# Splitting the experts' weights during the second cross attention, with the expert loops written out

## The chip, the cores and the metric

One NeuronCore of a Trainium2 chip runs the whole program. The metric is device time in microseconds (us) of one execution; before the change the median of three runs was 761.79 us (761.37 to 762.28). Four engines matter: TensorE (PE in the rows, its weight loads PEld), VectorE (DVE), ScalarE (ACT) and GpSimd (POOL). SP, the sync engine, issues the DMAs.

## The reference

A two-layer decoder on 1024 tokens of width 128 in float32: local attention, a cross attention against a context of 6404 rows, a frequency filter, causal attention with 16 heads, a second cross attention against the same context, and a mixture of eight experts. Cut to the parts that the change touches:

```python
x = x + _L0_ffn_ref(_layernorm(x), ...)            # a linear layer after a norm
x = x + _L1_attn_ref(_layernorm(x), ...)           # causal attention
x = x + _L1_xattn_ref(_layernorm(x), ctx_1024, W, b)
x = x + _L1_ffn_ref(_layernorm(x), ...)

def _L1_xattn_ref(ix, iother, W, b):
    ex, eother = ix @ W.T + b, iother @ W.T + b
    attn = softmax(ex @ eother.T)                  # 1024 x 6404
    return attn @ iother

def _L1_ffn_ref(x, W1, b1, W2, b2, gate_W, shared_W, ...):
    probs = softmax(flat @ gate_W); topk_w, topk_idx = top_k(probs, 2)
    combine = (one_hot(topk_idx, 8) * topk_w[..., None]).sum(axis=1)
    out = 0.5 * gelu(flat @ shared_W + shared_b)
    for e in range(8):
        h = gelu(flat @ W1[e] + b1[e])             # 128 -> 512
        out = out + combine[:, e:e + 1] * (h @ W2[e] + b2[e])
    return layernorm(out) * gamma + beta
```

## The kernel before

The program is written by hand, engine by engine, as a sequence of blocks. All engines meet at a block's end; inside a block each engine runs its own list in order and waits on semaphores.

**Cross attention** (`attend`, line 704) runs twice. The 1024 queries are four chunks of 256, the keys 26 blocks per chunk, so 104 blocks (`ALL`). For block b PE makes scores, ACT copies them to a ring in SBUF (L849), and DVE takes a running maximum from PSUM (L870; L867 at a chunk's start). At a chunk's end DVE joins the maxima (L875, L879), PE turns them, DVE makes row maxima and diagonals (L885 to L900), and PE spreads them (L823). 34 or 35 steps after its scores, a block is shifted by DVE (L910) and exponentiated by ACT (L841); PE multiplies by the values 38 steps after the scores (`LAG`). In 12 of a chunk's 26 blocks (`SPLIT`, odd ones) the probabilities are first split by POOL into two float16 parts: a copy (L761) and a subtraction (L763); PE then needs both (L793). POOL has nothing else there in the second attention; in the first, `meanwhile` gives it other work ahead of its first block.

**Norm and linear stages.** `norm_stage` (line 122) does statistics on DVE, an inverse root on POOL (L196, one for each half of the tokens), the scaling on DVE (L164), transposes on PE (L224) and a copy on ACT (L233). `pool_after` is run by POOL after its second root. `clear_keys` (L1009) is such a step: a memset of half of a 128x8192-word area, in the norm ahead of the first layer's linear stage for the second half. `linear_stage` has eight products on PE (L576), a bias on DVE from PSUM (L584) and an addition on DVE (L595). POOL is idle in it.

**Experts.** The last large block computes the gate, the shared layer and eight experts. An expert's two weight matrices (W1 and W2, 128x512 words each in SBUF) are split by POOL (`split_expert`, line 1427) in three instructions on 128x1024: a scaling by 64 in place (L1436), the rounded high part (L1440) and the rest (L1442). Experts 0 and 1 are loaded in the norm stage ahead and split at the block's start; then POOL adds a row to X (L1487), and a loop of three rounds (`Fori`) loads and splits experts 2 to 7, two a round, into the two slots of `WH` and `WL`. Before the high part is written, POOL waits until PE has read the slot's old weights. The other engines run the same loop: a unit k is one expert and one half of the tokens, 16 in all, four a round. In a unit PE makes four hidden products of 512 columns (three matmuls each, L1511 to L1513), ACT takes Gelu from PSUM (L1586, L1589), DVE rounds and subtracts (L1676, L1679, L1682), PE makes the outputs (48 matmuls of 128 columns), and DVE accumulates (L1690). PE runs the hidden part of unit k ahead of the output part of unit k - 1.

The gate is a chain of small instructions on DVE (L1614 to L1653) on tiles of 64 and 512 elements; those from L1629 to L1641 and L1653 are tensor_tensor with both inputs in SBUF. After it DVE does the rounding of unit 0. On PE the turn of the combination (L1498) stands behind the hidden parts of units 0 and 1 and waits for the chain's end; the output of unit 0 stands behind that.

Of the kernel before, what the change touches and what calls it, by code (L numbers as in the profile page):

```python
# [13 lines left out]
P = 128  # L14
TOKENS = 1024
TT = TOKENS // P
HALF = 512
# [30 lines left out]
def decoder_kernel(nc, a, out):  # L48


    with ExitStack() as ctx:
# [652 lines left out]
        def attend(finish, meanwhile=None):  # L704
# [43 lines left out]
            with nc.Block() as block:  # L748
                @block.gpsimd
                def _(pool):  # L750
                    if meanwhile is not None:
                        meanwhile(pool)
                    for b in range(ALL):
                        if is_split(b):
# [8 lines left out]
                            pool.tensor_tensor(low, slot(b), high, ALU.subtract).then_inc(s_pl, 1)  # L763

# [289 lines left out]
        norm_stage(X, XN, 1e-5, pool_after=lambda pool: clear_keys(pool, 1))  # L1054
        linear_stage(MIX[:, :], R["L0_ffn_bias"], False)
# [336 lines left out]
        B1S = work(7208, 2, HC)  # L1392
# [17 lines left out]
        WH, WL = (half_words(at, 4 * HIDDEN).rearrange("p (s w h) -> p s w h", s=2, w=2) for at in (10816, 11840))  # L1410
# [7 lines left out]
        def load_expert(sp, e, k):  # L1418

            s = s_wa if k == 0 else s_wb  # L1420
            sp.dma_start(RAW[:, k, 0, :], a["L1_ffn_W1"][bass.ds(e, 1), :, :].rearrange("e d h -> d (e h)")
                         ).then_inc(s, 16)
            sp.dma_start(RAW[:, k, 1, :].rearrange("p (c d) -> p c d", d=P),
                         a["L1_ffn_W2"][bass.ds(e, 1), :, :].rearrange("e (c p) d -> p (e c) d", p=P)
                         ).then_inc(s, 16)

        def split_expert(pool, i, k, free=None):

            e = i * 2 + k
            def by(k):  # L1430

                return FACTORS[:, k:k + 1].unsqueeze(2).broadcast_to([P, 2, HIDDEN])

            raw, high, low = RAW[:, k, :, :], WH[:, k, :, :], WL[:, k, :, :]
            pool.wait_ge(s_wa if k == 0 else s_wb, 32 * i + 32)
            pool.tensor_tensor(raw, raw, by(1), ALU.mult).then_inc(s_ws, 1)  # L1436
            if free is not None:
                free()
            pool.wait_ge(s_ws, e + 1)
            pool.tensor_tensor(high, raw, by(0), ALU.mult).then_inc(s_wh, 1)  # L1440
            pool.wait_ge(s_wh, e + 1)
            pool.tensor_tensor(low, raw, high, ALU.subtract).then_inc(s_wl, 1)  # L1442
# [5 lines left out]
        def load_gate_and_first(sp):  # L1448
# [4 lines left out]
            load_expert(sp, 0, 0)  # L1453
            sp.dma_start(B1, a["b1_cols"]).then_inc(s_b1, 16)
            load_expert(sp, 1, 1)
# [4 lines left out]
        attend(add_out)  # L1460
# [4 lines left out]
        s_ai, s_bc, s_hd, s_h, s_hg, s_hh, s_hl, s_y, s_acc = (sem(n) for n in (  # L1465
            "accumulator_started", "expert_biases_set", "expert_rounded", "expert_hidden", "expert_gelu",
# [298 lines left out]
```

## Time and profile before

| what | us |
|---|---|
| median of three runs | 761.79 |
| the profiled execution, its own time | 761.32 |
| its span, first to last instruction | 759.6 |
| around the span (start and end) | 1.7 |
| second cross attention, first scores to last division | 461.7 to 623.5 |
| norm ahead of the experts | 623.8 to 629.9 |
| experts' block, to the last accumulation | 630.1 to 749.7 |
| last norm and store | 750.0 to 759.6 |

The rows below come from one profiled execution. An instruction's row has its start, its duration, engine, line, operation, output and inputs, shapes, and how many merged instructions it stands for; in brackets the idle time of the engine just ahead of it and what ended that. Durations of merged instructions are from the first start to the last end.

### The profile page before, as it was taken

The page shows a single profiled execution, that of the slowest core. Times are in us where ns is not written, and L with a number is a line of the kernel's source. Part 1 is how long each engine was busy: PE and PEld are TensorE (multiplying, and loading weights), DVE is VectorE, ACT ScalarE, POOL GpSimd, SP SyncE. Part 2 cuts the span into 40 slices and gives each one's busy share as a digit, 9 for nine tenths or more (in the row PEclk, how much of TensorE's full clock was granted, in tenths as well). Part 3 has the DMA queues.
Part 4 walks back from the last instruction along what each step waited for, and adds up shares of the span by engine and source line. Part 5 has one row for each costly group of instructions (what it writes and reads, how often), then busy time and mean ns, then how long its engine had stood idle before and what let it go on. Part 6 is the DMA issues. An engine that isn't in the chain of part 4 may idle for free. (4 is left out here: it accounts for less than half of the span.)

```text
span 759.6 us, 14820 instructions
## 1 busy us (share of the span) xinstructions
PE 639.3 (84%) x5564; PEld 470.3 (62%) x5564; DVE 607.7 (80%) x1230; ACT 445.8 (59%) x714; POOL 327.6 (43%) x362
## 2 busy tenths in 40 slices
PE   2686989999999266789999869899999978698993
PEld 1475779999988133223333247799999875565663
DVE  4875799999993849898886156999999947899997
ACT  1626679788874014146667617788888735265551
POOL 2581716555587610121112310165555868165631
PEclk9869999999999559799999989999999996799997
DMA  7200000000000000000000000000000003011000
GB/s 245 72 1 2 1 1 2 3 1 2 1 2 1 0 1 0 0 1 1 1 1 1 1 1 1 1 2 2 2 2 2 1 4 104 9 29 56 28 0 28
DMA packets 9369, 11.64 MB, mean 15 GB/s; under 512 B 972, under 2 KB 7256, under 8 KB 9304
## 3 DMA queue, kind: packets, MB, share of 16 engines
q1 hardware_dynamic: 9160, 10.78, 4.7%
q8 instruction: 40, 0.66, 0.4%
q14 instruction: 25, 0.20, 0.1%
q10 hardware_dynamic: 144, 0.01, 0.0%
HBM read 10.26 MB, written 0.52 MB: 14 GB/s over the span
## 5 line engine op out<-in xcount | busy, mean ns | idle before, releaser
L841 ACT ACTIVATE BIG<-BIG,PBIAS 128x512 f32<-128x512 f32 x208 | 141.7, 708 | 28.3 <-DVE BIG L910 28.0
L870 DVE TENSOR_TENSOR RM<-PS,RM 128x512 f32<-128x512 f32 x192 | 128.1, 677 | 14.5 <-ACT BIG L849 10.9
L849 ACT ACTIVATE BIG<-PS 128x512 f32<-128x512 f32 x208 | 120.8, 582 | 23.1 <-PE PS L777 15.8
L910 DVE TENSOR_TENSOR BIG<-BIG,PS 128x512 f32<-128x512 f32 x200 | 131.0, 676 | 0.0
L761 POOL CAST BIG<-BIG 128x512 f16<-128x512 f32 x96 | 58.6, 611 | 137.0 <-ACT BIG L841 133.2
L763 POOL TENSOR_TENSOR BIG<-BIG 128x512 f16<-128x512 f32 x96 | 111.8, 1164 | 7.7
L775 PE MATMUL PS<-QH,CT 128*128 128x256 f16 (+1 forms) x408 | 112.0, 274 | 1.6 <-PEq L645 1.0
L776 PE MATMUL PS<-QL,CT 128*128 128x256 f16 (+1 forms) x408 | 112.0, 275 | 0.0
L777 PE MATMUL PS<-QH,CT 128*128 128x256 f16 (+1 forms) x408 | 111.9, 274 | 0.0
L805 PE MATMUL PS<-VN,BIG 128*128 128x129 f32 x832 | 111.9, 277 | 0.0
L1273 ACT ACTIVATE BIG<-PS 128x1024 f32<-128x1024 f32 (+3 forms) x96 | 73.3, 812 | 64.2 <-PE PS L1219 64.2
L1307 DVE TENSOR_REDUCE MXC<-PS 128x4 f32<-128x512 f32 x144 | 90.4, 684 | 21.1 <-PE PS L1207 20.9
L805 PEld LDWEIGHTS PS<-VN,BIG 128*128 128x128 f32 x832 | 101.2, 191 | 1.1
L1511 PE MATMUL PS<-BIG 128*128 128x128 f16 (+1 forms) x320 | 69.9, 256 | 11.2 <-DVE BIG L1682 8.5
L793 PE MATMUL PS<-VN,BIG 128*128 128x129 f16 x384 | 70.4, 219 | 4.8 <-POOL BIG L763 4.2
L795 PE MATMUL PS<-VN,BIG 128*128 128x128 f16 x384 | 70.5, 220 | 0.0
L797 PE MATMUL PS<-VN,BIG 128*128 128x129 f16 x384 | 70.2, 218 | 0.0
L1512 PE MATMUL PS<-BIG 128*128 128x128 f16 (+1 forms) x320 | 70.2, 256 | 0.0
L1586 ACT ACTIVATE BIG<-PS,BIG 128x512 f32<-128x512 f32 x64 | 42.5, 701 | 46.4 <-PE PS L1513 46.4
L1513 PE MATMUL PS<-BIG 128*128 128x128 f16 (+1 forms) x320 | 69.4, 255 | 0.0
L1207 PE MATMUL PS<-BIG 128*128 128x512 f16 x144 | 50.4, 402 | 2.1 <-DVE MXC L1307 1.8
L196 POOL TENSOR_TENSOR RS<-VE,NEGHALF 128x4 f32<-128x4 f32 x20 | 20.5, 1025 | 72.7 <-DVE VE L159 72.7
(233 smaller groups left out, 1217.7 us busy)
## 6 DMA issues: line engine op xcount, KB each, us to landing
BIG<-in_L_ffn_W SPq DMA_DIRECT2D x16, 256.0 KB, 3.1
VN<-in_ctx SPq DMA_DIRECT2D x1, 3200.0 KB
SQUARES<-in_squares SPq DMA_DIRECT2D x1, 960.0 KB, 5.3
ROWS_ALL<-in_rows SPq DMA_DIRECT2D x1, 576.0 KB, 6.4
X<-in_x SPq DMA_DIRECT2D x1, 512.0 KB, 4.4
SQUARES<-in_squares SPq DMA_DIRECT2D x1, 512.0 KB, 5.1
out<-X SPq DMA_DIRECT2D x2, 256.0 KB, 2.4
BF_ALL<-in_bf_squares SPq DMA_DIRECT2D x1, 96.0 KB, 5.1
```

Source lines behind the costliest of these rows:

```text
L763: pool.tensor_tensor(low, slot(b), high, ALU.subtract).then_inc(s_pl, 1)
L775: pe.matmul(o, CTH[:, keys], QH[:, qs], start=True, stop=False)
L776: pe.matmul(o, CTH[:, keys], QL[:, qs], start=False, stop=False)
L777: mm = pe.matmul(o, CTL[:, keys], QH[:, qs], start=False, stop=True)
L795: pe.matmul(o[:, 0:P], high[:, own], v[:, 1, 0:P], start=False, stop=False, skip_group_check=True)
L805: mm = pe.matmul(PS[:, OUT_BANK[c % 2], t * QW:t * QW + P + 1], slot(b)[:, k * QW + t * P:k * QW + (t + 1) * P], v, start=(j == 0 and k == ...
L841: act.activation(slot(b), slot(b), ACT.Exp, bias=PBIAS[0:rows_of(chunk(b)[1]), :]).then_inc(s_pr, 1)
L849: act.activation(slot(b), score_bank(b), ACT.Copy).then_inc(s_scc, 1)
L870: dve.tensor_tensor(r, score_bank(b), r, ALU.max).then_inc(s_ring, 1)
L910: dve.tensor_tensor(s2, s2, m.unsqueeze(1).broadcast_to([P, 2, QW]), ALU.subtract).then_inc(s_sub, 1)
L1273: act.activation(PB[:, n % PBS, 2 * pair:2 * pair + 2, 0:width], PS[:, 2 * pair:2 * pair + 2, 0:width], ACT.Exp, scale=float(HD) ** -0.5). ...
L1307: dve.tensor_reduce(MXC[:, maxima_home(lot), t % HT, :, k], PS[:, BANK[j], :].rearrange("p (i q) -> p i q", q=P), AX.X, ALU.max).then_inc( ...
```

## The change

- `attend` takes two more arguments: `loads`, run by SP during the block, and `between`, run by POOL at every block whose probabilities aren't split.
- In the second attention SP loads experts 0 to 5 (0 and 1 at once, each later one when the expert two before it is split, since they alternate between two areas, `NAT` and `XT`). POOL sets `FACTORS`, then splits experts 0 to 2 ahead of its first block of probabilities. Experts 3 to 5 are split in 18 pieces, one at each even block from 38 to 72.
- A piece is one of three instructions on 128x512: scaling, high part, rest. The high part is now a copy (tensor_copy) where it was a product by 1. Six experts therefore have places of their own (`EXPERT_HOMES`).
- Experts 6 and 7 are loaded in the norm stage and split at the start of the experts' block, in six instructions each, followed by the addition to X. Nothing of POOL's follows.
- The loops over rounds on PE, ACT and DVE are written out by Python; the loop's SP and POOL parts are gone. ACT reads the hidden bias directly, and its copy of it (L1577) is gone.
- The second memset of `clear_keys` moves from the norm stage into the linear stage behind it.

```diff
-        def attend(finish, meanwhile=None):
+        def attend(finish, meanwhile=None, loads=None, between=None):
...
+                if loads is not None:
+                    block.sync(loads)
...
+                        elif between is not None:
+                            between(pool, b)
...
-        norm_stage(X, XN, 1e-5, pool_after=lambda pool: clear_keys(pool, 1))
-        linear_stage(MIX[:, :], R["L0_ffn_bias"], False)
+        norm_stage(X, XN, 1e-5)
+        linear_stage(MIX[:, :], R["L0_ffn_bias"], False, meanwhile=lambda pool: clear_keys(pool, 1))
...
+        EARLY_EXPERTS, FIRST_EXPERTS = 6, 3
+        UNUSED_SQUARES = SQUARES[:, 1:17, :].rearrange("p k d -> p (k d)")
+        AFTER_RINGS = SLOTS * HALF + HIGHS * HALF // 2
+        EXPERT_HOMES = [OT[:, :], UNUSED_SQUARES[:, 0:1024], UNUSED_SQUARES[:, 1024:2048],
+                        work(AFTER_RINGS, 1024), work(AFTER_RINGS + 1024, 1024), work(AFTER_RINGS + 2048, 1024),
+                        work(10816, 1024), work(11840, 1024)]
+        def expert_parts(e):
+            parts = EXPERT_HOMES[e].bitcast(F16).rearrange("p (k w h) -> p k w h", k=2, w=2)
+            return parts[:, 0, :, :], parts[:, 1, :, :]
+        def expert_raw(e):
+            if e >= EARLY_EXPERTS:
+                return RAW[:, e % 2, :, :]
+            v = NAT[:, :, :].rearrange("p t d -> p (t d)") if e % 2 == 0 else XT[:, :]
+            return v.rearrange("p (w h) -> p w h", w=2)
...
-        def split_expert(pool, i, k, free=None):
...
-            raw, high, low = RAW[:, k, :, :], WH[:, k, :, :], WL[:, k, :, :]
-            pool.wait_ge(s_wa if k == 0 else s_wb, 32 * i + 32)
-            pool.tensor_tensor(raw, raw, by(1), ALU.mult).then_inc(s_ws, 1)
-            if free is not None:
-                free()
-            pool.wait_ge(s_ws, e + 1)
-            pool.tensor_tensor(high, raw, by(0), ALU.mult).then_inc(s_wh, 1)
-            pool.wait_ge(s_wh, e + 1)
-            pool.tensor_tensor(low, raw, high, ALU.subtract).then_inc(s_wl, 1)
...
+        def split_piece(pool, e, w, k):
+            raw, (high, low), m = expert_raw(e)[:, w, :], expert_parts(e), 2 * e + w + 1
+            if k == 0:
+                pool.wait_ge(s_wa if e % 2 == 0 else s_wb, 32 * (e // 2 + 1))
+                pool.tensor_tensor(raw, raw, FACTORS[:, 1:2].broadcast_to([P, HIDDEN]), ALU.mult).then_inc(s_ws, 1)
+            if k == 1:
+                pool.wait_ge(s_ws, m)
+                pool.tensor_copy(high[:, w, :], raw).then_inc(s_wh, 1)
+            if k == 2:
+                pool.wait_ge(s_wh, m)
+                pool.tensor_tensor(low[:, w, :], raw, high[:, w, :], ALU.subtract).then_inc(s_wl, 1)
+        def split_expert(pool, e):
+            for w in range(2):
+                for k in range(3):
+                    split_piece(pool, e, w, k)
+        def experts_between(pool, b):
+            m = b // 2 - LAG // 2
+            if b % 2 == 0 and 0 <= m < 6 * (EARLY_EXPERTS - FIRST_EXPERTS):
+                split_piece(pool, FIRST_EXPERTS + m // 6, m % 6 // 3, m % 3)
+        def early_experts_loaded(sp):
+            for e in range(EARLY_EXPERTS):
+                if e >= 2:
+                    sp.wait_ge(s_wl, 2 * (e - 1))
+                load_expert(sp, e)
+        def early_experts_split(pool):
+            pool.memset(FACTORS[:, 0:1], 1.0).then_inc(s_fs, 1)
+            pool.memset(FACTORS[:, 1:2], WSCALE).then_inc(s_fs, 1)
+            pool.wait_ge(s_fs, 2)
+            for e in range(FIRST_EXPERTS):
+                split_expert(pool, e)
...
-            load_expert(sp, 0, 0)
             sp.dma_start(B1, a["b1_cols"]).then_inc(s_b1, 16)
-            load_expert(sp, 1, 1)
+            for e in range(EARLY_EXPERTS, EXPERTS):
+                load_expert(sp, e)
         norm_stage(X, XN, 1e-5)
         query_stage(W["w1x_t"][:, :], C["L1_xattn_b"][:, 0:1], W["L1_xattn_W"][:, :], C["L1_xattn_b"][:, 0:1])
-        attend(add_out)
+        attend(add_out, early_experts_split, early_experts_loaded, experts_between)
...
-            @block.sync
-            def _(sp):
-                with sp.Fori(1, PAIRS) as i:
-                    for k in range(2):
-                        sp.wait_ge(s_wl, i * 2 + k - 1)
-                        load_expert(sp, i * 2 + k, k)
             @block.gpsimd
             def _(pool):
-                pool.memset(FACTORS[:, 0:1], 1.0).then_inc(s_fs, 1)
-                pool.memset(FACTORS[:, 1:2], WSCALE).then_inc(s_fs, 1)
-                pool.wait_ge(s_fs, 2)
-                split_expert(pool, 0, 0)
-                split_expert(pool, 0, 1)
+                for e in range(EARLY_EXPERTS, EXPERTS):
+                    split_expert(pool, e)
                 pool.tensor_tensor(X[:, :, :], X[:, :, :], over_tokens(R["L1_ffn_beta"]), ALU.add).then_inc(s_pb, 1)
-                with pool.Fori(1, PAIRS) as i:
-                    for k in range(2):
-                        split_expert(pool, i, k, lambda: pool.wait_ge(s_y, HT * (UPP * (i - 1) + 2 * k + 2)))
...
...
-                with pe.Fori(1, PAIRS) as i:
+                for i in range(1, PAIRS):
...
-                        if h == 0:
-                            act.activation(B1S[:, slot, :], B1[:, bass.ds(i * (2 * HC) + slot * HC, HC)],
-                                           ACT.Copy).then_inc(s_bc, 1)
-                            act.wait_ge(s_bc, i * 2 + slot + 1)
...
-                            bias = B1S[:, slot, c:c + 1]
+                            bias = B1[:, (i * 2 + slot) * HC + c:(i * 2 + slot) * HC + c + 1]
...
-                                                 scalar=CMB[:, h * HT + t, bass.ds(i * 2 + slot, 1)], in1=v,
+                                                 scalar=CMB[:, h * HT + t, i * 2 + slot:i * 2 + slot + 1], in1=v,
```

## Rows read from the trace of the kernel before

**Rows 1.** The page's first part: busy time, share and instructions of each engine.

```profile
PE 639.3 (84%) x5564; PEld 470.3 (62%) x5564; DVE 607.7 (80%) x1230; ACT 445.8 (59%) x714; POOL 327.6 (43%) x362
```

**Rows 2.** Windows: stretch, length, busy PE, PEld, DVE, ACT, POOL, granted clock, DMA, GB/s.

```profile
549.00:587.00 38.00, 38.00 (x409) 35.46 (x407) 35.27 (x63) 32.06 (x52) 21.18 (x24) 1.00 0.01 2
...
645.00:648.00 3.00, 0.00 (x0) 0.00 (x0) 2.96 (x2) 1.94 (x5) 3.00 (x2) 1.00 0.41 131
648.00:651.00 3.00, 0.00 (x0) 0.00 (x0) 2.79 (x7) 0.00 (x0) 0.12 (x1) 0.55 0.00 0
...
680.00:710.00 30.00, 26.45 (x298) 18.81 (x297) 30.00 (x47) 17.48 (x33) 19.89 (x9) 1.00 0.12 36
```

**Rows 3.** Timeline of ACT: the first Gelu of units 2, 4, 14 and 15.

```profile
662.00 0.69 ACT L1586 ACTIVATE BIG<-PS,BIG 128x512 f32<-128x512 f32 x1 [15.06 <-PE PS L1513]
...
672.53 0.69 ACT L1586 ACTIVATE BIG<-PS,BIG 128x512 f32<-128x512 f32 x1 [1.62 <-PE PS L1513]
...
735.13 0.69 ACT L1586 ACTIVATE BIG<-PS,BIG 128x512 f32<-128x512 f32 x1 [2.05 <-PE PS L1513]
...
740.40 0.69 ACT L1586 ACTIVATE BIG<-PS,BIG 128x512 f32<-128x512 f32 x1 [1.69 <-PE PS L1513]
```

**Rows 4.** Timelines of DVE and POOL: the same two subtractions without and beside GpSimd.

```profile
676.60 1.28 DVE L1676 TENSOR_TENSOR BIG<-BIG 128x512 f16<-128x512 f32 x2
...
680.71 3.88 DVE L1676 TENSOR_TENSOR BIG<-BIG 128x512 f16<-128x512 f32 x2
...
681.58 2.46 POOL L1442 TENSOR_TENSOR BIG<-BIG 128x1024 f16<-128x1024 f32 x1
```

**Rows 5.** Timeline of POOL, DVE and PE through the gate's chain.

```profile
630.32 1.89 POOL L1436 TENSOR_TENSOR BIG<-BIG,FACTORS 128x1024 f32<-128x1024 f32 x1
...
638.98 1.97 DVE L1629 TENSOR_TENSOR BIG<-BIG 128x64 f32<-128x64 f32 x1
...
640.94 2.12 POOL L1442 TENSOR_TENSOR BIG<-BIG 128x1024 f16<-128x1024 f32 x1
640.98 2.64 DVE L1634 TENSOR_TENSOR BIG<-BIG 128x512 f32<-128x512 f32 x1
...
643.03 2.79 POOL L1487 TENSOR_TENSOR X<-X,ROWS_ALL 128x1024 f32<-128x1024 f32 x1
...
648.70 0.69 DVE L1641 TENSOR_TENSOR BIG<-BIG 128x512 f32<-128x512 f32 x1
...
651.17 1.87 PE L1498 MATMUL PS<-SQUARES,BIG 128*8 128x128 f32 x8 [6.78 <-DVE BIG L1653]
```

**Rows 6.** Timeline: scaling in the norm with the memset, and in the next norm.

```profile
260.39 5.32 DVE L164 TENSOR_SCALAR XN<-X,MV,RS 128x128 f32<-128x128 f32 x8
...
261.54 3.51 POOL L1009 MEMSET BIG<- 128x4096 f32 x1
...
265.19 1.11 PE L224 MATMUL PS<-SQUARES,XN 128*128 128x128 f32 x4 [3.16 <-DVE XN L164]
...
275.75 2.35 DVE L164 TENSOR_SCALAR XN<-X,MV,RS 128x128 f32<-128x128 f32 x8
```

**Rows 7.** Second attention: a line group, timeline rows, and the page's DMA issues.

```profile
L763 POOL TENSOR_TENSOR BIG<-BIG 128x512 f16<-128x512 f32 x96 | 111.8, 1164 | 7.7
...
BIG<-in_L_ffn_W SPq DMA_DIRECT2D x16, 256.0 KB, 3.1
...
480.70 0.42 DVE L879 TENSOR_TENSOR RJ<-RM 128x256 f32<-128x256 f32 x1
...
490.87 0.61 POOL L761 CAST BIG<-BIG 128x512 f16<-128x512 f32 x1 [39.30 <-ACT BIG L841]
...
511.90 0.71 DVE L879 TENSOR_TENSOR RJ<-RM 128x256 f32<-128x256 f32 x1
...
573.82 0.61 POOL L761 CAST BIG<-BIG 128x512 f16<-128x512 f32 x1 [0.71 <-ACT BIG L841]
...
593.07 0.22 PE L793 MATMUL PS<-VN,BIG 128*128 128x129 f16 x1 [1.12 <-POOL BIG L763]
```

More of the change, by code:

```diff
@@ L1391, in decoder_kernel @@
         B1 = work(7168, EXPERTS * HC)
-        B1S = work(7208, 2, HC)
         B2 = work(7232, P)
@@ L1409, in decoder_kernel @@
         XH, XL = half_words(9792, TOKENS), half_words(10304, TOKENS)
-        WH, WL = (half_words(at, 4 * HIDDEN).rearrange("p (s w h) -> p s w h", s=2, w=2) for at in (10816, 11840))
+        EARLY_EXPERTS, FIRST_EXPERTS = 6, 3
[12 more added lines that the diff above has]
+            return v.rearrange("p (w h) -> p w h", w=2)
         HH, HL = (half_words(at, 2 * HC * HALF).rearrange("p (h c q) -> p h c q", h=2, c=HC) for at in (12864, 14912))
@@ L1416, in decoder_kernel, with load_expert @@
         FACTORS = sb("FACTORS", [P, 2])
[L1418 to L1425, printed above, removed]
-        def split_expert(pool, i, k, free=None):
-            e = i * 2 + k
-            def by(k):
-                return FACTORS[:, k:k + 1].unsqueeze(2).broadcast_to([P, 2, HIDDEN])
-            raw, high, low = RAW[:, k, :, :], WH[:, k, :, :], WL[:, k, :, :]
-            pool.wait_ge(s_wa if k == 0 else s_wb, 32 * i + 32)
-            pool.tensor_tensor(raw, raw, by(1), ALU.mult).then_inc(s_ws, 1)
-            if free is not None:
-                free()
-            pool.wait_ge(s_ws, e + 1)
-            pool.tensor_tensor(high, raw, by(0), ALU.mult).then_inc(s_wh, 1)
-            pool.wait_ge(s_wh, e + 1)
-            pool.tensor_tensor(low, raw, high, ALU.subtract).then_inc(s_wl, 1)
+        def load_expert(sp, e):
+            s = s_wa if e % 2 == 0 else s_wb
+            raw = expert_raw(e)
+            sp.dma_start(raw[:, 0, :], a["L1_ffn_W1"][e, :, :]).then_inc(s, 16)
+            sp.dma_start(raw[:, 1, :].rearrange("p (c d) -> p c d", d=P),
+                         a["L1_ffn_W2"][e, :, :].rearrange("(c p) d -> p c d", p=P)).then_inc(s, 16)
@@ L1452, in load_gate_and_first @@
             sp.dma_start(B2[0:EXPERTS, :], a["L1_ffn_b2"]).then_inc(s_gw, 16)
-            load_expert(sp, 0, 0)
             sp.dma_start(B1, a["b1_cols"]).then_inc(s_b1, 16)
-            load_expert(sp, 1, 1)
+            for e in range(EARLY_EXPERTS, EXPERTS):
+                load_expert(sp, e)
         norm_stage(X, XN, 1e-5)
         query_stage(W["w1x_t"][:, :], C["L1_xattn_b"][:, 0:1], W["L1_xattn_W"][:, :], C["L1_xattn_b"][:, 0:1])
-        attend(add_out)
+        attend(add_out, early_experts_split, early_experts_loaded, experts_between)
         norm_stage(X, XN, 1e-5, alongside=load_gate_and_first)
-        s_ai, s_bc, s_hd, s_h, s_hg, s_hh, s_hl, s_y, s_acc = (sem(n) for n in (
-            "accumulator_started", "expert_biases_set", "expert_rounded", "expert_hidden", "expert_gelu",
+        s_ai, s_hd, s_h, s_hg, s_hh, s_hl, s_y, s_acc = (sem(n) for n in (
+            "accumulator_started", "expert_rounded", "expert_hidden", "expert_gelu",
             "expert_gelu_high", "expert_gelu_low", "expert_out", "expert_added"))
@@ L1518, in hidden @@
                     if h == 0:
-                        pe.wait_ge(s_wl, i * 2 + slot + 1)
+                        pe.wait_ge(s_wl, 2 * (i * 2 + slot + 1))
                     for c in range(HC):
@@ L1523, in hidden @@
                         cols = slice(c * P, (c + 1) * P)
-                        product(PS[:, c, :], WH[:, slot, 0, cols], WL[:, slot, 0, cols], XH[:, half], XL[:, half],
+                        high, low = expert_parts(i * 2 + slot)
+                        product(PS[:, c, :], high[:, 0, cols], low[:, 0, cols], XH[:, half], XL[:, half],
                                 True, True).then_inc(s_h, 1)
@@ L1529, in output @@
                     slot, h = k // 2, k % 2
+                    high, low = expert_parts(i * 2 + slot)
                     pe.wait_ge(s_hl, (i * UPP + k + 1) * HC)
@@ L1539, in output @@
                             mm = product(PS[:, 4 + k % 2, mine], HH[:, h, c, mine], HL[:, h, c, mine],
-                                         WH[:, slot, 1, cols], WL[:, slot, 1, cols], c == 0, c == HC - 1)
+                                         high[:, 1, cols], low[:, 1, cols], c == 0, c == HC - 1)
                         mm.then_inc(s_y, 1)
@@ L1600, in _ @@
                 step(0, True)
-                with act.Fori(1, PAIRS) as i:
+                for i in range(1, PAIRS):
                     step(i, False)
@@ L1706, in _ @@
                 step(0, True)
-                with dve.Fori(1, PAIRS) as i:
+                for i in range(1, PAIRS):
                     step(i, False)
```

## The prediction

> **What bounds the kernel now.** I read the page's busy shares first, then windows by stage, then the timeline of the stages that the change touches. PE is busy 84% and DVE 80% of the span, POOL 43% [rows 1]: no engine bounds all of it, so each stage is taken by itself.
>
> In the experts' loop DVE is busy for all of 680 to 710 us, PE for 26.45 of those 30 us [rows 2]: DVE sets the pace. But its busy time is mostly waiting. The same two subtractions take 1.28 us alone and 3.88 us when POOL's split runs beside them; the longer pair ends just as POOL's instruction does (680.71 + 3.88 = 684.59, POOL 681.58 + 2.46 = 684.04, then one subtraction of 0.6) [rows 4]. So a DVE instruction with two SBUF inputs waits out the POOL instruction in progress. Units 2 to 4 without such meetings start 672.53 - 662.00 = 10.53 us apart for two, 5.27 each, and units 14 to 15 also 5.27; units 4 to 14 with them took 735.13 - 672.53 = 62.60 us, 6.26 each [rows 3].
>
> At the block's start the gate's chain suffers the same: 0.69 us alone, 2.64 us beside POOL for the same form, 1.97 us for a tiny one [rows 5]. PE stands idle 6.78 us for its end [rows 5] and finds itself at the lower clock: the granted share falls from 1.00 at 645 to 648 us to 0.55 at 648 to 651 us [rows 2].
>
> In the norm with the memset, eight scalings take 5.32 us where the next norm needs 2.35; PE waits 3.16 us for the second half [rows 6].
>
> In the second attention, 549 to 587 us (one chunk), PE is busy all 38 us, DVE 35.27, POOL 21.18 [rows 2]. POOL has room there; PE doesn't.
>
> **The loop.** Six experts' splits (two in each of three rounds) leave it. DVE's unit falls to about 4.1 us (two subtractions 676.60 to the next unit's at 680.71 [rows 4]), under PE's 5.27. What is late next is PE. Ten units at 5.27 are 52.7 us against 62.60: **-9.9 us**. Bounds: both samples give 5.27, so -9.6 to -10.2 for 0.03 us more or less a unit if PE paces; if a hand-over between engines that DVE now hides added 0.3 us to each, -6.9. The loops' writing out and ACT's lost copy I cost at nothing: units 3 and 4 straddle the loop's entry inside the 10.53 us [rows 3], and ACT isn't the pace (17.48 of 30 us [rows 2]). If that cover failed, two remaining round ends could show a few tenths. The loads of experts 2 to 7 leave SP's queue in the block; nobody waits for them now.
>
> **The gate.** Experts 6 and 7 are still split at the block's start, so the chain isn't freed. Only the pieces are shorter: a scaling of half of 1.89 [rows 5], about 1.0 us, a copy of 0.61 and a rest of 1.16 [rows 7]; with gaps 2.97 us for three, 11.9 for twelve, against 3 instructions of 1.9 to 2.5 us for each expert. I lay them out from 630.1 us, POOL and DVE alternating as the rows do (DVE's 2.64 us ends 0.6 us after POOL's 640.94 + 2.12 = 643.06; POOL's next is then stretched to 2.79 [rows 5]). DVE's first two subtractions push POOL by 1.2 us; the ninth POOL instruction ends at 639.9, so the tiny product ends at 640.0 (640.95 before); then the next three 512-element steps end at 641.6, 642.8 and 644.6, each behind a piece; the fourth, L1641, waits for the addition to X and ends at 647.5 (649.4 before). The chain ends about 649.1 where it ended at 651.1, just ahead of PE's 651.17 [rows 5]: **-2.0 us**. Bounds: 0 (each meeting costs as before) and -5 (POOL is through before the 512-element steps). Expert 0's weights being ready earlier is worth nothing: PE is busy with gate and shared products until 637 us. POOL's later list is empty, so nothing queues behind it.
>
> **The norm.** The second memset leaves the scaling: 5.32 - 2.35 = **-3.0 us**. It goes beside eight products in the linear stage, where POOL has nothing; 3.51 us [rows 6] end before that stage's first DVE instruction with two SBUF inputs, the addition at L595, 4 us after the stage's start. If that cover failed, POOL's next root would come later: 0 to +1 us. I keep -3.0, bounds -2 to -3.1.
>
> **The attention.** POOL has 18 pieces more and 3 experts ahead. The shifts and maxima each have an input in PSUM and run at their usual time beside POOL: DVE's 35.27 us of 38 for 63 instructions [rows 2] contain no wait of that kind. What can be held are the joins, rows and diagonals at a chunk's end (L875 to L900). The trace has it small: L879 takes 0.42 us with POOL idle and 0.71 us beside a copy [rows 7].
>
> *Early experts.* SP issues at the block's start, 461.7 us; a load lands 3.1 us after its issue [rows 7], so POOL starts near 465 us. Expert 2 waits for expert 0's area and its load, which fits under expert 1's split. Three experts are 18 instructions, 18 x 0.99 = 17.8 us: through at about 482 us, 9 us ahead of the first probabilities at 490.87 [rows 7]. But the first joins stand at 480 us (L879 at 480.70 [rows 7]); there POOL was idle. Now they meet the last pieces: half a piece for the one, nearly a whole one for the other, +1.4 us, and everything of the attention follows the joins. Bounds 0 (POOL is through) to +2.3 (two subtractions of 1.16).
>
> *Pieces between.* A split block costs POOL 0.61 + 1.16 and gaps, and leaves 0.71 us idle in a tight place [rows 7]; a chunk has 38 - 21.18 = 16.8 us free [rows 2] for 13 pieces of 0.99, 12.9 us. So it fits, with a lag of up to 0.8 us after a subtraction, and PE shows no idle time in that chunk [rows 2] that would say POOL is already late. The end is different: at 593.07 us PE waits 1.12 us for POOL's part [rows 7], so there a lag counts, and the last pieces (blocks 66 to 72) run just there, as does the join at 587 us. One held join (+0.7) and the last subtraction's lag (+0.8): +1.5 us, bounds 0 to +2.5. Together **+2.9 us**, bounds 0 to +4.8.
>
> The row shows a DVE instruction waiting for POOL [rows 4]. The Trainium skill, "SBUF — State Buffer", section "SBUF: two separate sides", says that DVE and GpSimd share a pair of ports under an exclusive lock held for the whole instruction, taken by DVE instructions in a two-port mode or, against a GpSimd instruction that reads SBUF, with two SBUF inputs. It speaks against this change: work moved under DVE's joins would hold them in full, which is the +2.9 us; went it by L879's 0.29 us in the row alone for each of three joins, the attention would cost about +0.9 and the forecast be 747.5.
>
> **Sum.** -9.9 - 2.0 - 3.0 + 2.9 = -12.0 us. The sum is made against the profiled execution, 761.32 us (span 759.6 and 1.7 around it), 0.5 us under the median of the three runs; I take 749.3 + 0.2 = **749.5 us**.
>
> **Rivals.**
> 1. *The attention hides everything*: POOL is through ahead of 480 us and the lags vanish. For it: 16.8 us of room in a chunk. Against: PE's wait at 593 us. 749.5 - 2.9 = 746.6 us.
> 2. *The clock holds*: the grant fell about 4 us after PE's last work (651.17 - 6.78 = 644.4 us) [rows 2, 5]. If the gate's chain ended before that, PE would keep the higher level, and the first output part, 48 matmuls, would save about 2 us (half of a 5.27 us unit, which at the lower of the two levels takes up to twice as long). It needs -3 us from the chain rather than -2. 749.5 - 1 - 2 = 746.5 us.
> 3. *The loop is not PE's*: with DVE freed, the chain from PE through ACT and DVE back takes 5.6 us. For it: DVE must finish a unit's rounding before the next output. Against: 10.53 us for two [rows 3]. +3.3: 752.8 us.
> 4. *Part of it doesn't do what it says*: the gate's chain meets as many POOL instructions as before, its pieces being more, or the memset still delays the scaling's successor. +2 to +3: 752 us.
> 5. *Slower*: POOL becomes the pace of the attention from block 38 on. Each piece stands ahead of the next split in POOL's list, PE waits for that split, and everything behind waits for PE. If the room were not there when the probabilities come, 18 x 0.99 = 17.8 us would fall on the path, with +1.4 for the joins: 761.5 - 14.9 + 19.2 = 765.8 us. It decides once pieces cost the path over 15 us, that is nearly all their time. Against it: 16.8 us of room and PE's full 38 us [rows 2].
>
> **How the numbers follow.** Forecast 0.56 (749.5, its own range 747.5 to 751.5), rival 1 0.14, rival 2 0.07, rival 3 0.11, rival 4 0.08, rival 5 0.04. The range goes to rivals 1 and 2 below and 3 and 4 above with a term's bound added: 745.5 to 753.5. Faster by over 0.2% (1.5 us, about what a measurement of this kernel can tell from no change): all but rival 5 and a mixture of 3, 4 and a dear attention: 0.94; within 0.2% 0.02; slower 0.04.
>
> **What would show it.** Loop: units 4 to 14 near 5.27 us apart, L1676 at 0.64 us each, PE full. Gate: L1634 and L1635 at 1.2 to 1.8 us, PE's wait at L1498 near 4.8 us. Norm: eight L164 in 2.35 us. Attention: L875 and L879 longer at the first chunk's end, first L761 later by about 1.4 us, POOL near 90% in chunk 1 and 2 with no PE wait, a longer PE wait after the scores end. I am wrong if units still stand over 5.6 us apart, or if PE waits for L763 all through the attention.

## The result, and the profile after

The changed kernel takes **748.78 us** (median of four runs, 748.26 to 749.79) against 761.58 us for the kernel before in the same session: ratio **0.983, 95% interval 0.9815 to 0.985**. The forecast was 749.5 us with a range of 745.5 to 753.5. The profiled execution took 748.69 us with a span of 747.0, 12.6 us under the span of before; the sum had said -12.0.

First come the busy times of the profile's page, then windows in the form of [rows 2].

```profile
PE 637.5 (85%) x5564; PEld 470.8 (63%) x5564; DVE 582.4 (78%) x1230; ACT 444.4 (59%) x706; POOL 316.8 (42%) x386
```

```profile
549.00:587.00 38.00, 37.80 (x412) 35.24 (x409) 35.69 (x63) 31.22 (x51) 32.78 (x37) 1.00 0.05 16
...
645.00:648.00 3.00, 0.17 (x2) 0.15 (x3) 2.83 (x7) 1.21 (x3) 0.49 (x1) 1.00 0.00 0
648.00:651.00 3.00, 0.96 (x10) 0.56 (x9) 3.00 (x7) 0.00 (x0) 0.00 (x0) 0.67 0.00 0
651.00:654.00 3.00, 3.00 (x30) 3.00 (x31) 3.00 (x7) 0.00 (x0) 0.00 (x0) 0.50 0.00 0
654.00:657.00 3.00, 3.00 (x29) 2.90 (x28) 1.15 (x2) 0.00 (x0) 0.00 (x0) 0.69 0.00 0
...
680.00:710.00 30.00, 30.00 (x345) 21.96 (x344) 24.70 (x58) 21.45 (x36) 0.00 (x0) 1.00 0.01 2
```

The loop's window has turned round against [rows 2]: PE is busy for all 30 us and DVE for 24.70 of them, POOL does nothing. In the attention's chunk POOL's busy time went from 21.18 to 32.78 us, and PE stayed at 37.80 of 38. After the gate the granted clock still falls to its lower level (0.50 is 1.2 of 2.4 GHz), somewhat later than in [rows 2].

To see where the 12.6 us went, I cut the last part of the span at instructions that both kernels have: the first statistics (L153) of the norm ahead of the second attention, the first copy of its scores (L872; L867 in the kernel before), L153 of the experts' norm, the first Gelu of unit 2, and L153 of the last norm. After, by the timelines of DVE and ACT:

```profile
444.17 0.87 DVE L153 BATCH_NORM_STATS2 ST<-X 128x6 f32<-128x128 f32 x4 [0.32 <-PEq L1353]
...
623.41 0.87 DVE L153 BATCH_NORM_STATS2 ST<-X 128x6 f32<-128x128 f32 x4 [0.32 <-PEq L748]
...
658.93 0.69 ACT L1610 ACTIVATE BIG<-PS,BIG 128x512 f32<-128x512 f32 x1 [12.72 <-PE PS L1539]
...
727.43 0.69 ACT L1610 ACTIVATE BIG<-PS,BIG 128x512 f32<-128x512 f32 x1 [1.69 <-PE PS L1539]
...
737.07 0.87 DVE ST L153 x4
```

(The last of these is from the chain of waits.) The same cuts in each profiled run, in us:

| kernel | norm and query | attention | gate, to unit 2 | unit 2 to the last norm |
|---|---|---|---|---|
| before | 15.37 | 160.59 | 38.20 | 88.03 |
| after | 15.70 | 163.54 | 35.52 | 78.14 |
| e1_memset_back | 15.36 | 163.44 | 35.26 | 78.14 |
| e2_loops_only | 15.69 | 160.65 | 38.31 | 88.03 |
| e3_between_narrow | 15.28 | 161.70 | 34.43 | 78.14 |
| e4_late_narrow | 15.30 | 163.54 | 28.74 | 78.14 |
| e5_late_paced | 15.31 | 163.41 | 28.73 | 78.14 |
| e6_beside_tt | 15.30 | 163.41 | 35.25 | 96.44 |
| e7_beside_memset | 15.29 | 163.52 | 35.21 | 86.29 |
| e8_early_load | 15.69 | 162.37 | 34.43 | 78.14 |
| e9_pieces_sooner | 15.38 | 161.93 | 35.95 | 78.14 |
| e10_all | 15.29 | 160.91 | 28.73 | 78.14 |
| e11_paced_sooner | 16.81 | 163.37 | 28.66 | 78.14 |

Where no edit touches it, the attention comes out within 0.2 us from run to run, the last stage within 0.01, the first within 0.4 (one run apart, told of at the end), and only the gate moves by more. The whole times of one kernel's runs scatter by 1.0 to 5.4 us. So these cuts carry the experiments that are worth one or two microseconds, and the medians only the larger ones.

From before to after: attention +2.95, gate -2.68, loop and end -9.89, and from L153 of the norm of [rows 6] to L153 of the next one -3.03 (15.37 to 12.34). The stages that no edit touches differ by -0.5 to +0.4 us each and sum to +0.05.

**The gate and the norm** by the timelines, to be read against [rows 5] and [rows 6]:

```profile
260.27 2.35 DVE L164 TENSOR_SCALAR XN<-X,MV,RS 128x128 f32<-128x128 f32 x8
264.05 3.51 POOL L1014 MEMSET BIG<- 128x4096 f32 x1 [2.58 <-POOLq L145]
...
638.58 0.67 DVE L1653 TENSOR_TENSOR BIG<-BIG 128x64 f32<-128x64 f32 x1
639.28 1.43 DVE L1658 TENSOR_TENSOR BIG<-BIG 128x512 f32<-128x512 f32 x1
640.63 1.09 DVE L1659 TENSOR_TENSOR BIG<-BIG 128x512 f32<-128x512 f32 x1
641.76 1.53 DVE L1662 TENSOR_TENSOR BIG<-BIG 128x512 f32<-128x512 f32 x1
643.33 2.72 DVE L1665 TENSOR_TENSOR BIG<-BIG 128x512 f32<-128x512 f32 x1
...
642.70 2.79 POOL L1517 TENSOR_TENSOR X<-X,ROWS_ALL 128x1024 f32<-128x1024 f32 x1
...
647.83 1.04 PE L1524 MATMUL PS<-SQUARES,BIG 128*8 128x128 f32 x8 [4.07 <-DVE BIG L1677]
650.91 0.29 PE L1537 MATMUL PS<-OT,BIG 128*128 128x128 f16 x1 [2.04 <-DVE BIG L1706]
```

The memset stands in the linear stage and holds nobody. In the gate each of DVE's five steps from L1653 to L1665 still waits for an instruction of POOL, but for a shorter one; the longest, 2.72 us, lies over the addition to X, whole as before.

**The attention** by the timelines, against [rows 7]:

```profile
476.62 1.04 POOL L1453 TENSOR_TENSOR NAT<-NAT,FACTORS 128x512 f32<-128x512 f32 x1
476.63 1.57 DVE L880 TENSOR_TENSOR RM<-RM 128x512 f32<-128x512 f32 x1
478.24 0.71 DVE L884 TENSOR_TENSOR RJ<-RM 128x256 f32<-128x256 f32 x1
478.75 1.21 POOL L1459 TENSOR_TENSOR SQUARES<-NAT,SQUARES 128x512 f16<-128x512 f32 x1
...
488.69 0.61 POOL L764 CAST BIG<-BIG 128x512 f16<-128x512 f32 x1 [8.72 <-ACT BIG L846]
...
547.18 1.24 DVE L880 TENSOR_TENSOR RM<-RM 128x512 f32<-128x512 f32 x1
...
591.09 1.71 DVE L905 TENSOR_SCALAR DG<-SQUARES,MX 128x128 f32<-128x128 f32 x2
```

The last early piece (L1459) ends at 479.96 us, 3.3 us behind the start of the first join, and both joins pay for it: L880 takes 0.69 us where nothing holds it (below) and loses 0.88 here, and L884 takes 0.71 us where [rows 7] have 0.42 and loses 0.29. At the third and fourth chunk's end L880 loses 0.55 and 0.46 us (at the fourth it takes 1.15 us from 585.76); at the second, 509.00 us, it takes its 0.69.

### The profile page after: what moved, and what is told of

It reads as the page before. It is cut to its first block and busy times, and to the rows that moved or that the text cites. A ratio compares the mean times of both kernels' runs of the same rounds, so it can differ in the third digit from the quotient of the medians.

```text
span 747.0 us, 14523 instructions
## 1 busy us (share of the span) xinstructions
PE 637.5 (85%) x5564; PEld 470.8 (63%) x5564; DVE 582.4 (78%) x1230; ACT 444.4 (59%) x706; POOL 316.8 (42%) x386
## 5 line engine op out<-in xcount | busy, mean ns | idle before, releaser
L1224 PE MATMUL PS<-BIG 128*128 128x512 f16 (+3 forms) x192 | 46.5, 334 | 2.4 <-ACT BIG L1278 1.2
L224 PE MATMUL PS<-SQUARES,XN 128*128 128x128 f32 x48 | 14.6, 437 | 38.6 <-DVE XN L164 38.4
L780 PEld LDWEIGHTS PS<-QH,CT 128*128 128x128 f16 (+1 forms) x408 | 39.7, 97 | 8.3 <-issue 2.0
```

The lines of the kernel that those rows point to most:

```text
L780: pe.matmul(o, CTH[:, keys], QH[:, qs], start=True, stop=False)
```

## The experiments

All ratios are against the kernel before, run beside them.

### e2_loops_only: is the writing out of the loops worth anything?

```
-            with dve.Fori(1, PAIRS) as i:
+            for i in range(1, PAIRS):
...
```

(The same on SP, POOL, PE and ACT, in the kernel before.)

> The kernel before with its five expert loops written out and nothing else moved. My theory: the loops cost nothing, since DVE, which paces them, is held by POOL's splits and not by branches: 761.6 us within 0.3, units 4 to 14 still 6.26 us apart. Rival, that part of the loop's -9.9 us came from the writing out (a branch and a fetch at each of two round ends on the path): a gain of 1 to 5 us, 756.5 to 760.5 us, with longer gaps at units 8 and 12 in the kernel before that are gone here.

Measured: 762.25 us, ratio 1.0006 (0.9997 to 1.0016). The cut from unit 2 to the last norm is 88.03 us in both. The group by line over 680 to 710 us (count, busy us, mean ns), first of the kernel before, then of this run:

```profile
L1676 DVE TENSOR_TENSOR BIG<-BIG 128x512 f16<-128x512 f32 x10 | 14.2, 1457 | 0.0
L1676 DVE TENSOR_TENSOR BIG<-BIG 128x512 f16<-128x512 f32 x10 | 14.2, 1459 | 0.0
```

The subtractions are held as before. The Trainium skill, "Runtime: NRT & Kernel Launch", section "Instruction fetch mechanics", says that a taken branch to code outside the fetched pages stalls for a fetch and gives this as a reason to unroll. Here that stall, if there was one, was not on the path. So the writing out alone gains nothing. The test has a limit: DVE sets the pace here and could cover a stall on another engine, and the changed kernel with its loops kept, where PE sets the pace, was not run. One row suggests that they cost nothing there either: units 2 to 4 of the kernel before straddle the loop's entry and still stand 5.27 us apart [rows 3], PE's pace.

### e6_beside_tt and e7_beside_memset: what holds DVE in the loop?

Both put work on POOL beside the loop of the changed kernel, three instructions for each expert, that no other engine waits for.

```
+                for i in range(1, PAIRS):
+                    for k in range(2):
+                        pool.wait_ge(s_y, HT * (UPP * (i - 1) + 2 * k + 2))
+                        for _ in range(3):
...
+                            pool.tensor_tensor(work(17000, 2, HIDDEN), RAW[:, 0, :, :], RAW[:, 1, :, :], ALU.mult).then_inc(s_dm, 1)
```

and in the second run `pool.memset(work(17000, 2752), 0.0)` in place of the last line.

> The changed kernel with three dummy subtractions' worth of POOL work for each expert of rounds 1 to 3, at the cadence that the splits had before: tensor_tensor 128x1024, two inputs in SBUF, the result read by nobody, so no other engine waits for it. Theory A (an instruction of POOL that reads SBUF holds DVE's subtractions in the loop by itself): the loop's gain is given back, units 6.2 us apart, +8 to +10 us, 757 to 759 us, L1700 at 1.4 us mean in place of 0.69. Rival B (what cost in the loop before was waiting for split weights or for freed buffers, not the meeting of two instructions): +0, 748.8 us.

> The same as the run with dummy tensor_tensor, with memsets of 128x2752 words (about 2.4 us each) in their place, which write and read nothing. If only instructions of POOL that read SBUF hold DVE's two-input subtractions, L1700 and L1706 stay at 0.69 us, and only the casts (L1703, 0.42 us) are held, as the scalings of the norm were; with 0.9 us of a unit spare on DVE and a held cast costing 1.2 us in the mean, +0 to +4 us, 749 to 753 us. If any instruction of POOL holds them, L1700 rises to 1.4 us as with tensor_tensor, +8 to +10 us, 757 to 759 us.

Measured: 768.02 us with the tensor_tensor, ratio 1.010 (1.008 to 1.012), and 757.42 us (one run) with the memset. The groups of DVE (over 680 to 710 us) and of POOL (over the whole loop), first with tensor_tensor, then with memset:

```profile
L1710 DVE TENSOR_TENSOR BIG<-BIG 128x512 f16<-128x512 f32 x10 | 16.3, 1666 | 0.0
L1713 DVE CAST BIG<-BIG 128x512 f16<-128x512 f32 x8 | 7.3, 952 | 0.0
...
L1526 POOL TENSOR_TENSOR BIG<-BIG 128x1024 f32<-128x1024 f32 x18 | 51.7, 2872 | 42.8 <-PE PS L1549 41.9
```

```profile
L1713 DVE CAST BIG<-BIG 128x512 f16<-128x512 f32 x10 | 13.5, 1386 | 0.0
L1710 DVE TENSOR_TENSOR BIG<-BIG 128x512 f16<-128x512 f32 x9 | 6.0, 682 | 0.7 <-ACT BIG L1623 0.7
...
L1526 POOL MEMSET BIG<- 128x2752 f32 x18 | 44.0, 2446 | 40.6 <-PE PS L1549 39.9
```

Undisturbed, the same forms take 692 and 423 ns (the changed kernel):

```profile
L1700 DVE TENSOR_TENSOR BIG<-BIG 128x512 f16<-128x512 f32 x12 | 8.3, 692 | 4.5 <-ACT BIG L1613 4.5
...
L1703 DVE CAST BIG<-BIG 128x512 f16<-128x512 f32 x12 | 5.1, 423 | 0.8
```

An instruction of POOL that reads SBUF holds DVE's subtraction with two SBUF inputs (1666 ns in the mean for 692) and its casts (952 for 423), with no data between them: theory A stands, and waiting for weights or buffers (rival B) is not needed. In the kernel before it had a small part: from 672 to 736 us PE's waits end on POOL's split for 1.6 us in all and on DVE for 6.6, but DVE, never idle there, set the pace. The additions with an input in PSUM (L1714 in the changed kernel) take 0.34 us in all three kernels. A memset, which reads nothing, leaves the subtractions at 0.68 us and holds only the casts. The Trainium skill, "SBUF — State Buffer", section "SBUF: two separate sides", says of the lock on the shared ports that a DVE instruction with two SBUF inputs takes part in it only against a GpSimd operation that reads SBUF. The trace agrees: 1666 ns beside tensor_tensor, 682 beside memset.

Both prices were larger than expected, 19 us where I said 8 to 10 and 8.6 where I said 0 to 4. One sum fits them and the kernel before. A pair of units takes 10.54 us with POOL idle, 11.90 with memsets (ACT's first Gelu at 676.65 and 688.55 us) and 13.67 with tensor_tensor (691.29 and 704.96); before it took 12.52. In a pair DVE is held for 3.2 us with memsets (two casts 3.98 for 0.75), 5.4 with tensor_tensor (4.57 for 1.28 and 2.90 for 0.75), and about 4.3 before (3.88 for 1.28 [rows 4], and the two casts behind them 2.45 for 0.75). Of that 1.9 to 2.3 us is free, since DVE is busy for only 24.70 of 30 us; the rest lengthens the pair: 1.36, 3.13 and 1.98. My expectations had forgotten that two casts in a row meet two instructions of POOL, and that a dummy with an f32 result takes 2.87 us where the split's had 2.46 [rows 4].

### e1_memset_back: the norm's term

```
-        norm_stage(X, XN, 1e-5)
-        linear_stage(MIX[:, :], R["L0_ffn_bias"], False, meanwhile=lambda pool: clear_keys(pool, 1))
+        norm_stage(X, XN, 1e-5, pool_after=lambda pool: clear_keys(pool, 1))
+        linear_stage(MIX[:, :], R["L0_ffn_bias"], False)
```

> The changed kernel with one edit undone: the second memset stands again in the norm's stage, beside the scaling. My theory (the prediction's third term, -3.0 us): the eight scalings take 5.3 us again in place of 2.35, everything behind them is later by that, so the time is 748.8 + 3.0 = 751.8 us. Rival, that the memset's place is hidden and the norm's gain came from the new block being built differently: 748.8 us.

Measured: 751.07 us, ratio 0.986 (0.984 to 0.988). The medians differ by 2.3 us, with intervals that overlap; the span, 750.2, is 3.2 us over that of the changed kernel, and from L153 of this norm to L153 of the next one it is 15.37 us again, after 12.34. DVE's timeline:

```profile
260.59 5.31 DVE L164 TENSOR_SCALAR XN<-X,MV,RS 128x128 f32<-128x128 f32 x8
```

The scaling, one SBUF input with its scalars, is held by a memset as the casts were. The term of -3.0 us stands, and the rival (a gain from elsewhere in the new build) is out.

### e4_late_narrow and e5_late_paced: what is left in the gate

```
-            raw, (high, low), m = expert_raw(e)[:, w, :], expert_parts(e), 2 * e + w + 1
+            n = 8 if e in NARROW else HIDDEN
+            raw, (high, low), m = expert_raw(e)[:, w, 0:n], expert_parts(e), 2 * e + w + 1
...
-                    high, low = expert_parts(i * 2 + slot)
+                    high, low = expert_parts((i * 2 + slot) % 6)
```

(`NARROW` is (6, 7) here. The outputs of the three instructions are narrowed to n columns in the same way.)

> The changed kernel in which the twelve pieces of experts 6 and 7, beside the gate's chain, work on 8 columns: most of these two experts' split is left out, and they are multiplied with the weights of experts 0 and 1. Tells what is left of the gate's loss. My theory (DVE's chain is held by POOL's instructions alone): five subtractions of 0.7 us and four tiny operations end about 4.4 us earlier, PE's wait of 4.07 us at L1524 all but goes, 748.8 - 4.4 = 744.4 us; up to 2.5 us more if the granted clock then stays at its higher level from 648 to 657 us. Rival (the chain's own ACT steps and hand-overs set its length): -1.5 us or less, over 747 us.

The other keeps the whole work and moves it:

```
-                for e in range(EARLY_EXPERTS, EXPERTS):
-                    split_expert(pool, e)
                 pool.tensor_tensor(X[:, :, :], X[:, :, :], over_tokens(R["L1_ffn_beta"]), ALU.add).then_inc(s_pb, 1)
+                for m in range(6 * (EXPERTS - EARLY_EXPERTS)):
+                    pool.wait_ge(s_y, HT * (m + 1))
+                    split_piece(pool, EARLY_EXPERTS + m // 6, m % 6 // 3, m % 3)
```

> The whole computation: the addition to X stands first in POOL's list of the experts' block, and the twelve pieces of experts 6 and 7 come one for each unit of the loop, each behind the unit's outputs. My theory: the gate's chain is freed but for the one addition (-3 to -4.4 us, and some of the low clock's loss), and one piece a unit, holding DVE by 0.5 to 1.1 us, fits in the 0.93 us that DVE has free in a unit of 5.27: 748.8 - 4 = 744.8 us, 742.5 to 747. Rival (a held instruction in each unit costs its length, since the subtractions stand between ACT and PE): units at 5.5 to 5.9 us, +2.5 to +7 in the loop, 747 to 752 us.

Measured: 740.53 us with narrow pieces, ratio 0.9725 (0.971 to 0.974), and with paced ones 742.82 us, ratio 0.975 (0.974 to 0.977). In both the cut to unit 2 falls from 35.52 to 28.7 us, by 6.8. DVE, PE and ACT, then a window, of the run with narrow pieces:

```profile
638.91 0.22 DVE L1655 TENSOR_TENSOR BIG<-BIG 128x64 f32<-128x64 f32 x1
639.16 0.69 DVE L1660 TENSOR_TENSOR BIG<-BIG 128x512 f32<-128x512 f32 x1
...
643.42 0.23 DVE L1679 TENSOR_TENSOR BIG<-BIG 128x64 f32<-128x64 f32 x1
...
643.92 1.04 PE L1526 MATMUL PS<-SQUARES,BIG 128*8 128x128 f32 x8
...
652.47 0.69 ACT L1612 ACTIVATE BIG<-PS,BIG 128x512 f32<-128x512 f32 x1 [5.93 <-PE PS L1541]
```

```profile
648.00:651.00 3.00, 3.00 (x42) 2.90 (x40) 3.00 (x6) 0.00 (x0) 0.00 (x0) 1.00 0.00 0
```

From the tiny product to the last step the chain takes 643.65 - 638.91 = 4.74 us; in the changed kernel, where L1677 ends at 647.78, it was 647.78 - 638.58 = 9.20. So 4.5 us of the 6.8 are DVE's holds. The other 2.3 are the clock: PE no longer stands idle ahead of the turn, and the grant stays at 1.00 from 645 to 657 us where the changed kernel fell to 0.50. The same PE work from the turn to the first Gelu of unit 2 takes 652.47 - 643.92 = 8.55 us, after 658.93 - 647.83 = 11.10, and PE's wait for unit 0 in it is only 0.2 us shorter (1.83 for 2.04). The rival (ACT and hand-overs set the chain) is out. The medians are 8.2 and 6.0 us lower. The first is more than its stage shows; its profiled execution is the slowest of its five. The three kernels with paced pieces (this one and the two at the end) take 2.1 to 2.2 us around the span where all others take 1.7 to 1.8, so they lose 0.4 us that no trace shows; what it is stays open.

In the run with paced pieces the loop does not pay: its cut is the same 78.14 us, and POOL's row shows who waits.

```profile
683.57 1.53 POOL L1453 TENSOR_TENSOR BIG<-BIG,FACTORS 128x512 f32<-128x512 f32 x1 [3.62 <-PE PS L1540]
688.82 1.11 POOL L1456 CAST BIG<-BIG 128x512 f16<-128x512 f32 x1 [3.72 <-PE PS L1540]
```

```profile
680.00:710.00 30.00, 30.00 (x354) 22.43 (x353) 24.75 (x56) 20.42 (x35) 7.02 (x6) 1.00 0.00 1
```

The pieces are stretched (1.53 for 1.04, 1.11 for 0.61), DVE's busy time is 24.75 us as against 24.70, and PE is full. Released by the unit's outputs, a piece meets DVE's additions from PSUM and its last subtraction; it waits there itself, and is over when ACT delivers the next unit.

### e3_between_narrow and e9_pieces_sooner: the pieces between the probabilities

The first makes the 18 pieces of experts 3 to 5 narrow (the edit of the narrow pieces above, with NARROW = (3, 4, 5) and `% 3`). The second moves them:

```
-            m = b // 2 - LAG // 2
+            m = b // 2 - 14
```

> The changed kernel in which the 18 pieces between the probabilities' parts work on 8 columns in place of 512: most of experts 3 to 5's split is left out, and experts 3 to 7 are multiplied with the weights of experts 0 to 2 (whose pieces are whole). Waits, order and number of instructions stay. My theory (part of the prediction's attention term: pieces cost only where a lag counts, 0.4 us at the boundary near 549 us and 1.4 us behind the end of the scores): 748.8 - 1.8 = 747.0 us, with PE's wait at L798 back to 1.1 us. Rival A (the room in POOL hides the pieces altogether): 748.8 us. Rival B (each piece costs a part of its length on the path): -5 us or more, under 744 us.

> The whole computation: the 18 pieces between the probabilities' parts come five pairs of blocks sooner (blocks 28 to 62 in place of 38 to 72), so that none is left when the scores end. My theory (1.4 us of the attention's +2.9 come from the last pieces behind the end of the scores, where PE waits 3.2 us for POOL): PE's wait at L798 falls to 1.1 us, L905 to 0.8 us, and the time to 748.8 - 1.4 = 747.4 us; the 0.4 us at the boundary near 549 us stay. Rival (a piece costs the same wherever it stands): 748.8 us.

Measured: 745.93 us, ratio 0.980 (0.978 to 0.982), and 746.37 us, ratio 0.9795 (0.978 to 0.9815). The attention's cut is 1.84 and 1.61 us shorter than in the changed kernel. Here are PE's waits from 500 to 626 us (us, times, longest), first of the changed kernel, then of the one with the pieces sooner, whose L880 at the boundary near 547 us is shown too:

```profile
PE PS L798 <- POOL BIG L766: 2.3, 4, 1.1
PE PS L828 <- DVE DG L905: 0.6, 2, 0.4
```

```profile
PE PS L798 <- POOL BIG L766: 1.1, 1, 1.1
...
546.70 0.69 DVE L880 TENSOR_TENSOR RM<-RM 128x512 f32<-128x512 f32 x1
```

(The expectation's 3.2 us for this wait was too high; the view gives 2.3. It was also wrong that the loss at the boundary would stay: L880 is free there now.) The pieces between cost 1.8 us in all, and nearly all of it through the joins and diagonals at two chunk ends and the lag behind the last scores, not by their length: 18 pieces are some 17 us of POOL's time. Moved five pairs of blocks ahead, the same pieces cost 0.2 us, so the rival (the same cost wherever they stand) is out. The gate's cut differs by -1.1 and +0.4 us in these two runs, though neither edit reaches it; that is the clock again (last section).

### e8_early_load: the joins at the first chunk's end

```
-            for e in range(EARLY_EXPERTS):
+            for e in range(1, EARLY_EXPERTS):
...
-        norm_stage(X, XN, 1e-5)
+        norm_stage(X, XN, 1e-5, alongside=lambda sp: load_expert(sp, 0))
```

> The whole computation: expert 0's weights are loaded one stage earlier, so that POOL doesn't wait 3.57 us for them at the second attention's start. My theory (the +1.17 us at the first joins is their meeting with the last early pieces, which end at 479.96 us, behind the joins' start at 476.63): POOL is through before the joins, the joins take their 0.4 us, 748.8 - 1.2 = 747.6 us. Rival (the shift at the joins comes from the loads' traffic or from elsewhere): 748.8 us.

Measured: 748.39 us, ratio 0.984 (0.982 to 0.985): no gain in the whole time that can be told from none. In the trace the attention's cut is 1.17 us shorter, and the joins are free (POOL's last piece ends at 477.96 us, the first join starts at 478.52):

```profile
478.52 0.69 DVE L880 TENSOR_TENSOR RM<-RM 128x512 f32<-128x512 f32 x1
479.25 0.42 DVE L884 TENSOR_TENSOR RJ<-RM 128x256 f32<-128x256 f32 x1
```

So the +1.17 us at the joins are their meeting with the last early pieces. The profiled run lost the gain ahead of the edit: the L153 that stands at 444.17 us in the changed kernel comes only at 446.06, 1.1 us of that within the first 55 us and another 0.8 by 252 us, before anything was changed; why was not tried. The time alone would have refuted a right theory.

### e10_all and e11_paced_sooner: a better version

The three edits together (paced pieces, pieces sooner, early load), and the same without the early load.

> The whole computation, three edits together: the addition to X first and one piece of experts 6 and 7 for each unit of the loop, expert 0's weights loaded a stage earlier, the pieces between sooner. If the three are independent: 742.8 (the run with the first of them) - 1.2 - 1.4 = 740.2 us. If the early load gives nothing, as its time suggested though its trace shows 1.2 us less in the attention: 741.4 us.

> The same without the early load of expert 0: 742.8 - 1.4 = 741.4 us. With the run of all three it gives the early load's worth: 1.2 us between the two if the trace is right, 0 if the stage ahead gives back what the attention gains.

Measured: **740.75 us, ratio 0.972 (0.970 to 0.974)**, and 742.22 us, ratio 0.973 (0.971 to 0.975). With all three the attention's cut is 160.91 us, 0.3 over that of the kernel before, and the gate's 28.73: 2.6 of the +2.95 us and 6.8 us of the gate are recovered, and the intervals of this ratio and of the changed kernel's 0.983 are apart. The early load's worth by the medians is 1.5 us with overlapping intervals; by its own trace above 1.17.

## Why the prediction was right, point by point

**The loop, -9.9, measured -9.9.** Units 2 to 15 took 727.43 - 658.93 = 68.50 us after 78.40, each 5.27. PE sets the pace, as 30.00 of 30 us says. Rival 3 (a chain back to PE of 5.6 us) did not come. Costing the written-out loops at nothing fits e2_loops_only, within that test's limit; the mechanism is shown by e6_beside_tt.

**The norm, -3.0, measured -3.03.** e1_memset_back gives it back.

**The gate, -2.0, measured -2.68.** The layout had the right pieces beside the right steps, but let DVE's first two subtractions push POOL by 1.2 us. Of the first nine pieces only two were stretched (by 0.34 and 0.32 us), the ninth piece ended 9.4 us behind the first one's start rather than 9.8 (639.17 - 629.74, where 639.9 - 630.1 was forecast), and the third long step ended 13.55 us behind it rather than 14.5 (643.29, forecast 644.6). So the addition to X, which the fourth long step has to wait out, began about that much sooner. The chain ended 2.95 us earlier (counted from the experts' norm) where I had 2.0. The term as a whole was mis-sized by 0.7 us; part of its size is the clock's return, which by itself moves this stage by more than 1 us between runs (34.4 to 36.0 us in kernels with this chain).

**Rival 2, the clock, misplaced.** I had put its point at -3 us from the chain. The chain gave -2.95, PE's wait fell to 4.07 us, and the turn still ran at the higher level (1.04 us, 1.87 in [rows 5]); in e3, e8 and e9, with the same chain, it took 1.87, so the point lies about there. But PE then waited 2.04 us more, for DVE's rounding of unit 0, which I had not counted, and the grant fell to 0.67, 0.50 and 0.69 over 648 to 657 us. It held where PE had work there, as in e4_late_narrow, with 1.83 us as the longest wait. Its worth, 2 us in the prediction, is 2.3.

**The attention, +2.9, measured +2.95.** The early joins were to cost 1.4 and cost 1.17 (e8_early_load takes just that away); the end was to cost 1.5 and cost about 1.4. What I missed is 0.4 us at the boundary near 547 us: I put nothing on the join there, and it met a piece. Two terms a little large and one left out gave a sum that is right by more than its parts are, and that is luck. The alternative of +0.9 us, from the one row with a small hold, was too low: with a POOL instruction of 1.0 to 1.2 us in progress the join waits until it has ended (0.88, 0.55 and 0.46 us). The rule that the prediction quotes from the Trainium skill, "SBUF — State Buffer", section "SBUF: two separate sides", agrees. POOL as the pace (rival 5) was far off: 32.78 of 38 us busy, PE 37.80.

**The signs named in advance.** These came: units at 5.27, L1700 at 0.69 each, L1658 at 1.43, PE's wait at 4.07 (I said 4.8), eight L164 in 2.35, the joins longer, and the first split of probabilities later by 1.17 us (30.31 us from the first scores, 29.14 before). Two came only in part: L1659 at 1.09 is just under the 1.2 to 1.8 us that I gave, and POOL was busy for 32.78 of 38 us (86%) in one chunk, but for 23.11 from 509 to 547 us, since the first piece starts only at 540.94.

## What to carry to other kernels

Before moving work to GpSimd, list the VectorE instructions that will run beside it by their inputs: those with a PSUM input go on, those with two SBUF inputs and the casts and scalings from SBUF to SBUF wait until GpSimd's instruction has ended, and each meeting costs what is left of it, less what VectorE has free there. Moved work is cheap where its release falls into VectorE's PSUM instructions and leaves the joins alone; one piece for each unit, released by that unit's outputs, cost nothing in a loop that a burst of three lengthened by a fifth. Cut the trace at instructions that both kernels share: stage lengths settle a microsecond that the whole time doesn't.

## What the runs showed of the hardware that I had not expected

The clock's return moves between runs in a stage whose code is the same. In e11_paced_sooner the stage ahead of the attention, untouched by the edit, took 16.81 us for 15.3, and the attention, which should have been near 161.9, 163.37. The four products at L654, the same in both, took 3.19 us there and 2.11 in the changed kernel. Windows of that run, then of the changed kernel:

```profile
454.00:457.00 3.00, 3.00 (x5) 1.06 (x4) 0.08 (x1) 1.28 (x2) 0.00 (x0) 0.51 0.00 0
...
460.00:463.00 3.00, 3.00 (x18) 2.22 (x17) 1.16 (x2) 1.19 (x2) 0.00 (x0) 0.56 0.72 225
```

```profile
454.00:457.00 3.00, 3.00 (x15) 1.80 (x13) 0.84 (x2) 1.88 (x3) 0.00 (x0) 0.92 0.00 0
...
460.00:463.00 3.00, 3.00 (x30) 2.67 (x29) 3.00 (x5) 2.77 (x5) 0.96 (x1) 1.00 0.96 313
```

With the same products in PE's list, one run was granted 0.51 and 0.56 of the full clock where the other had 0.92 and 1.00, and lost nearly 3 us there. What decides it was not tried. And a memset, which reads nothing, is no free filler: it left every two-input subtraction alone and still cost 8 us through the casts.
